# Softmax of a two-block transformer: subtraction and some high halves on VectorE, one wide exponential, four probability buffers

### What is the reference?

```python
# block 1 (L0), block 2 (L1) differ in heads, rotation and norms
sim = einsum('bhnd,bhmd->bhnm', q, k) * DH ** (-0.5)
a = softmax(sim, axis=-1)
o = einsum('bhnm,bhmd->bhnd', a, v)          # 256 keys in self-, 120 in cross-attention
x = o @ wo + bo + x
...
h = gelu(norm(x) @ w1 + b1)
x = h @ w2 + b2 + x
```

### Which lines change?

In ca1 VectorE subtracts the maximum while it moves the scores from PSUM to the f32 buffer (D), ScalarE then takes one exponential over all 480 numbers in place with a constant bias, and the next scores wait for D instead of E. In sa1 every other high half is made by VectorE (HV). There are four f32 buffers (prob) instead of three; v32 now shares the memory of t2[1]. In sa0 and ca0 the shift N is made by ScalarE. The planner's lengths are altered to match, and it orders the steps anew.

```diff
 P_SCALE = 1024.0
 QK = 8
 PATIENCE = 0.2
+NE, NPH, NPT = 4, 4, 8
 CHUNK = 1024
 
 
...
         self.rope = DH == 64
         self.small = DH == 16
         self.vbias = self.small and not cross
+        self.diff = self.small and cross
+        self.shift = "ACT" if self.rope else "DVE"
         if self.att:
             self.DH = DH
             self.NK = NC if cross else N
...
 
         return (2 * q, 2 * q + 1) if self.cross else (q,)
 
+    def high(self, i):
+
+        return ("DVE", "HV") if self.vbias and i % 2 else ("ACT", "HA")
+
     def units(self, q, j):
 
         if self.rope:
...
                        "V": 0.65 if cross and not rope else 1.35, "OT": 0.3, "F1": 1.35, "MOD": 1.7,
                        "WO": 1.35 if rope or not att else 0.7, "S": {64: (2.0, 3.4), 16: (1.0, 1.7)}[st.DH][cross]
                        if att else 0, "AV": (0.5 if cross else 0.95) if rope else 1.5},
-        "DVE": lambda: {"W": 1.4, "LN": 1.3, "LX": 1.1, "CN": 0.6, "CX": 0.5, "LNT_out": 0.7, "CT_out": 0.6,
+        "DVE": lambda: {"W": 1.4, "LN": 1.3, "LX": 1.4, "CN": 0.6, "CX": 0.5, "LNT_out": 0.75, "CT_out": 0.75,
                         "CP_out": 0.45, "Q_out": 1.4, "K_out": 1.4, "V_raw": 0.85,
-                        "V_out": 1.5 if att and st.vbias else 0.7 if rope else 0.45, "M": 0.68, "N": 0.2,
-                        "NO": 0.7 if rope else 0.8, "OT_out": 0.42, "F1_out": 0.75, "WO_out": 0.7,
+                        "V_out": 0.84 if att and st.vbias else 0.7 if rope else 0.45, "M": 0.68, "N": 0.27,
+                        "D": 0.68, "HV": 0.55,
+                        "NO": 0.68 if rope else 0.76, "OT_out": 0.42, "F1_out": 0.75, "WO_out": 0.7,
                         "MOD_out": 0.5, "COEF": 0.9},
         "ACT": lambda: {"W": 1.07, "LNT_out": 1.85, "CT_out": 1.5, "CP_out": 1.15, "Q_out": 0.95,
                         "K_out": 1.7 if cross else 2.4, "V_out": 0.85 if att and st.vbias else 0.6 if rope else 0.45,
-                        "E": 1.4 if cross else 0.85, "H": 0.63, "OT_out": 0.4, "F1_out": 1.6},
-        "POOL": lambda: {"LN": 1.0, "CN": 0.75, "XB": 1.3, "Q_out": 1.46, "K_out": 1.46, "H": 1.16},
+                        "E": (0.62 if st.diff else 1.52) if cross else 0.96, "HA": 0.66, "N": 0.2, "OT_out": 0.4, "F1_out": 1.6},
+        "POOL": lambda: {"LN": 1.15, "CN": 0.8, "XB": 1.38, "Q_out": 1.46, "K_out": 1.46, "H": 1.16},
     }[eng]()[what]
 
 
...
                 n, s0 = o + 4 * q, self.set_at[G, 4 * q]
                 self.add("PE", "S", t, q, n - 3, (qk, "Q_out", t, st.groups(q)[-1] if st.rope else 0),
                          (qk, "K_out", t, q if st.rope else 0),
-                         *[("ACT", "E") + self.sets[s] for s in range(max(0, s0 - 4), s0)])
+                         *[("DVE" if self.sets[s][0].st.diff else "ACT", "D" if self.sets[s][0].st.diff else "E")
+                           + self.sets[s] for s in range(max(0, s0 - 4), s0)])
                 for j in range(4):
                     s, i = s0 + j, 4 * q + j
                     self.add("DVE", "M", t, i, n + j - 3, ("PE", "S", t, q))
-                    if s % 2:
-                        self.add("DVE", "N", t, i, n + j - 3, ("DVE", "M", t, i))
+                    if st.diff:
+                        self.add("DVE", "D", t, i, n + j - 3, ("DVE", "M", t, i),
+                                 ("POOL", "H") + self.sets[s - NE])
+                    elif s % 2:
+                        self.add(st.shift, "N", t, i, n + j - 3, ("DVE", "M", t, i))
                 for j in range(4):
                     s, i = s0 + j, 4 * q + j
-                    self.add("ACT", "E", t, i, n + j - 3, ("DVE", "N", t, i | 1),
-                             ("POOL", "H") + self.sets[s - 3] if s >= 3 else None)
-                    self.add("ACT", "H", t, i, n + j, ("ACT", "E", t, i),
-                             ("SP", "H") + self.sets[s - 4] if s >= 4 else None)
-                    self.add("POOL", "H", t, i, n + j, ("ACT", "H", t, i))
+                    self.add("ACT", "E", t, i, n + j - 3, ("DVE", "D", t, i) if st.diff else (st.shift, "N", t, i | 1),
+                             ("POOL", "H") + self.sets[s - NE] if s >= NE else None)
+                    self.add(*st.high(i), t, i, n + j, ("ACT", "E", t, i),
+                             ("SP", "H") + self.sets[s - NPH] if s >= NPH else None)
+                    self.add("POOL", "H", t, i, n + j, st.high(i) + (t, i))
                     self.add("SP", "H", t, i, n + j - 9, ("POOL", "H", t, i),
-                             ("PE", "AV") + self.set_read[s - 8] if s >= 8 else None)
+                             ("PE", "AV") + self.set_read[s - NPT] if s >= NPT else None)
                 for i, (tile, units) in enumerate(st.products(q)):
                     at, k = n + 4 + lead["AV"] + i, self.tile_at[G, tile]
                     need = 0 if not st.rope else (max(h_ for _j, _u, h_, _tt in units) // 8 + 1) * st.KT - 1
...
             def low_half(t, i):
 
                 s, st = set_of(t, i), t.st
-                pool.wait_ge(p_hi, s + 1)
+                if st.high(i)[0] == "DVE":
+                    pool.wait_ge(p_hi_v, nth("HV", t, i) + 1)
+                else:
+                    pool.wait_ge(p_hi, nth("HA", t, i) + 1)
                 view = lambda x: x[:, 0:st.UN * st.KT * P].rearrange("p (u n) -> p u n", u=st.UN)[:, :, 0:st.NK]
                 g.tensor_tensor(view(phl[s % NPH][:, LO, :]),
                                 prob[s % NE][:, 0:st.UN * st.NK].rearrange("p (u n) -> p u n", u=st.UN),
...
                     last.then_inc(v_hi, 1)
                 elif what == "E":
                     s = set_of(t, i)
-                    act.wait_ge(max_ready, s // 2 + 1)
-                    if s >= NE:
-                        act.wait_ge(p_lo, s - NE + 1)
-                    for u in range(st.UN):
-                        c = slice(u * st.NK, (u + 1) * st.NK)
-                        last = a.activation(prob[s % NE][:, c], ps_s[i % 4][:, c], ACT.Exp,
-                                            bias=negmax[s // 2 % 2][:, s % 2, u:u + 1])
-                    last.then_inc(e_ready, 1)
-                elif what == "H":
+                    if st.diff:
+                        act.wait_ge(d_ready, nth("D", t, i) + 1)
+                        p = prob[s % NE][:, 0:st.UN * st.NK]
+                        a.activation(p, p, ACT.Exp, bias=lnscale[:, 0:1]).then_inc(e_ready, 1)
+                    else:
+                        act.wait_ge(max_ready, s // 2 + 1)
+                        if s >= NE:
+                            act.wait_ge(p_lo, s - NE + 1)
+                        for u in range(st.UN):
+                            c = slice(u * st.NK, (u + 1) * st.NK)
+                            last = a.activation(prob[s % NE][:, c], ps_s[i % 4][:, c], ACT.Exp,
+                                                bias=negmax[s // 2 % 2][:, s % 2, u:u + 1])
+                        last.then_inc(e_ready, 1)
+                elif what == "N":
+                    s = set_of(t, i)
+                    act.wait_ge(max_raw, s + 1)
+                    a.activation(negmax[s // 2 % 2][:, :, 0:st.UN], rawmax[s // 2 % 2][:, :, 0:st.UN],
+                                 ACT.Identity, bias=lnscale[:, 0:1]).then_inc(max_ready, 1)
+                elif what == "HA":
                     s = set_of(t, i)
                     act.wait_ge(e_ready, s + 1)
                     if s >= NPH:
...
                     dve.wait_ge(max_raw, s + 1)
                     v.tensor_scalar(negmax[s // 2 % 2][:, :, 0:st.UN], rawmax[s // 2 % 2][:, :, 0:st.UN],
                                     math.log(P_SCALE), None, ALU.add).then_inc(max_ready, 1)
+                elif what == "D":
+                    s = set_of(t, i)
+                    dve.wait_ge(max_raw, s + 1)
+                    dve.wait_ge(p_lo, s - NE + 1)
+                    view = lambda x: x[:, 0:st.UN * st.NK].rearrange("p (u n) -> p u n", u=st.UN)
+                    v.tensor_tensor(view(prob[s % NE]), view(ps_s[i % 4]),
+                                    rawmax[s // 2 % 2][:, s % 2, 0:st.UN].unsqueeze(2).to_broadcast([P, st.UN, st.NK]),
+                                    ALU.add).then_inc(d_ready, 1)
+                elif what == "HV":
+                    s = set_of(t, i)
+                    dve.wait_ge(e_ready, s + 1)
+                    if s >= NPH:
+                        dve.wait_ge(pt_in[(s - NPH) % NPT], 16 * ((s - NPH) // NPT + 1))
+                    v.tensor_copy(phl[s % NPH][:, HI, :], prob[s % NE][:, :]).then_inc(p_hi_v, 1)
                 elif what == "NO":
                     n = plan.tile_at[t.G, i]
                     dve.wait_ge(av_done, nth("AV", *plan.tile_last[t.G, i]) + 1)
...
                                            lambda s, k, r: w[0:r, s, k, :], rows_)
                 elif what == "S":
                     n = nth("S", t, i)
-                    if n:
```

(19 more changed lines are left out.)

### What does the profiler show before the change?

One profiled execution on the slowest core, in us unless ns is written; L12 is line 12 of the kernel. 1 busy time (PEld: TensorE's weight loads), 2 busy tenths in 40 slices (PEclk: granted clock), 3 DMA queues, 4 the chain that ended last, 5 costly groups with the idle time before them and its releaser, 6 DMA issues.

```text
span 1372.8 us, 35023 instructions
## 1 busy us (share of the span) xinstructions
PE 1084.0 (79%) x13248; PEld 846.5 (62%) x13248; DVE 899.7 (66%) x2020; ACT 880.7 (64%) x2199; POOL 718.2 (52%) x798
## 2 busy tenths in 40 slices
PE   5787879988988888888889976656676676766898
PEld 3566657766766666666678854434554555555777
DVE  6589978888777887777665465544554465554453
ACT  3456756565565655555465587767887788778664
POOL 3656766777756655555322246554555555434220
PEclk9799999999999999999999987666676665566899
DMA  7556775665664464444421148667776767565300
GB/s 235 138 101 124 153 119 100 115 121 100 114 100 93 96 125 82 81 78 79 84 69 40 39 101 144 138 131 125 140 141 118 141 150 131 113 110 108 78 32 32
DMA packets 445687, 148.32 MB, mean 108 GB/s; under 512 B 408848, under 2 KB 442960, under 8 KB 445520
## 3 DMA queue, kind: packets, MB, share of 16 engines
q1 hardware_dynamic: 445520, 146.08, 54.9%
HBM read 32.77 MB, written 12.58 MB: 33 GB/s over the span
## 4 chain that ended last, share of the span: by engine, by line
PE 46%; DVE 17%; ACT 15%; issue 8%; POOL 8%; DMA 5%; SPq 1%; ACTq 0%; POOLq 0%; DVEq 0%
PE ps_j L1342 18%; PE ps_j L1547 13%; ACT prob L1046 7%; POOL phl L895 6%; PE ps_s L1479 6%; DVE rawmax L1280 5%; PE ps_s L1496 5%; DMA probT<-phl 3%; PE ps_o L1519 3%; DVE t L1211 2%; ACT phl L1055 2%; ACT t L1084 2%; DVE t L1210 2%; DVE xhat L1170 1%; DVE oT L1308 1%
## 5 line engine op out<-in xcount | busy, mean ns | idle before, releaser
L895 POOL TENSOR_TENSOR phl<-prob,phl 128x512 f16<-128x512 f32 (+1 forms) x384 | 437.2, 1161 | 324.9 <-ACT phl L1055 324.4
L1046 ACT ACTIVATE prob<-ps_s,negmax 128x256 f32<-128x256 f32 (+1 forms) x1024 | 340.6, 430 | 178.3 <-DVE negmax L1286 156.4
L1280 DVE TENSOR_REDUCE rawmax<-ps_s 128x2 f32<-128x512 f32 (+1 forms) x384 | 246.7, 671 | 139.5 <-PE ps_s L1496 106.2
L1342 PE MATMUL ps_j<-hT,wsplit 128*128 128x256 f16 x2208 | 295.4, 291 | 29.3 <-ACT t L1084 8.5
L1342 PEld LDWEIGHTS ps_j<-hT,wsplit 128*128 128x128 f16 x2208 | 220.0, 104 | 88.2 <-ACT t L1084 12.8
L1519 PE MATMUL ps_o<-vaug,probT 128*128 128x65 f16 (+3 forms) x4608 | 171.1, 185 | 77.5 <-DMA probT<-phl 63.0
L1055 ACT ACTIVATE phl<-prob 128x512 f16<-128x512 f32 (+1 forms) x384 | 226.2, 653 | 1.5
L1519 PEld LDWEIGHTS ps_o<-vaug,probT 128*128 128x128 f16 (+1 forms) x4608 | 158.9, 100 | 99.5 <-DMA probT<-phl 66.2
L1547 PE MATMUL ps_j<-wsplit,oT 128*128 128x256 f16 x1344 | 172.0, 290 | 22.3 <-DVE oT L1308 19.1
L1547 PEld LDWEIGHTS ps_j<-wsplit,oT 128*128 128x128 f16 x1344 | 135.7, 103 | 52.7 <-DVE oT L1308 17.5
L859 POOL TENSOR_TENSOR yt<-xt,rowsb 128x512 f32<-128x512 f32 x48 | 66.4, 1384 | 138.3 <-DMA x_after_ca<-yt 54.6
(11 more groups left out here) (110 smaller groups left out, 1410.7 us busy)
## 6 DMA issues: line engine op xcount, KB each, us to landing
probT<-phl SPq DMA_TRANSPOSE x384, 3.3
x_after_sa<-yt SPq DMA_DIRECT2D x16, 256.0 KB, 2.3
xt<-x_after_sa SPq DMA_DIRECT2D x16, 256.0 KB, 2.9
x_after_ca<-yt SPq DMA_DIRECT2D x16, 256.0 KB, 2.4
xt<-x_after_ca SPq DMA_DIRECT2D x16, 256.0 KB, 2.7
xt<-in_x SPq DMA_DIRECT2D x8, 256.0 KB, 2.9
wload<-in_L_xcond_sa_wkv SPq DMA_DIRECT2D x4, 512.0 KB, 4.2
x_after_ff<-yt SPq DMA_DIRECT2D x8, 256.0 KB, 2.1
```

What stands on the lines that cost most here:

```text
L895: g.tensor_tensor(view(phl[s % NPH][:, LO, :]), prob[s % NE][:, 0:st.UN * st.NK].rearrange("p (u n) -> p u n", u=st.UN), view(phl[s % NPH] ...
L1046: last = a.activation(prob[s % NE][:, c], ps_s[i % 4][:, c], ACT.Exp, bias=negmax[s // 2 % 2][:, s % 2, u:u + 1])
L1280: v.tensor_reduce(raw[:, s % 2, 0:st.UN], ps_s[i % 4][:, 0:st.UN * st.NK].rearrange("p (u n) -> p u n", u=st.UN), AX_X, ALU.max, negate=Tr ...
L1342: last = te.matmul(ps_out, lhsT(a_, k, r), rhs(b_, k, r), start=(n == 0), stop=(n == len(todo) - 1))
```

### How fast was the old version?

| | |
|---|---|
| time, median of 3 runs | 1379.62 us (1376.67 to 1381.85) |
| profiled execution | 1374.56 us, span 1372.8 us |
| PE / PEld | 1084.0 us (79%) / 846.5 us (62%) |
| VectorE (DVE) | 899.7 us (66%) |
| ScalarE (ACT) | 880.7 us (64%) |
| GpSimd (POOL) | 718.2 us (52%) |

### What was expected?

The prediction took ScalarE to bound the last attention, ScalarE to be busiest in the third, and PE in the first two. Its sum was 1379.6 - 35 - 15 - 5 = 1325 us, range 1290 to 1362.

### Did it help?

Run time went down by 4.1%.

The kernel takes 1321.04 us (1320.38 to 1322.31, 4 runs) against 1378.14 us for the kernel before beside it: ratio 0.9585, 95% interval 0.9559 to 0.9612. The profiled execution has a span of 1319.4 us.

A forecast was written before the change was run, and what follows sets the result against it.

The forecast's parts named there:

- The last attention: Last attention: one exponential instead of four saves ScalarE 57 us, VectorE has room for the subtraction; about 35 us reach the end.
- The third attention: Third attention: every other high half leaves ScalarE, a fourth f32 buffer loosens waits, transposes then set the pace; 15 us gained.
- 42 us off ScalarE: Third attention: moving every other high half to VectorE relieves ScalarE of 64 x 0.65 us, 42 us.
- The first two attentions: First two attentions: 96 shifts leave VectorE while PE is the busiest engine; 5 us gained.
- PE is the busiest engine there; I count 5 us: First two attentions: with PE the busiest engine, moving 96 shifts off VectorE gains only 5 us.
- The 429 ns: First two attentions: time that each of the 96 shifts was said to take on VectorE.
- The strongest way to the slower side: VectorE copies and subtractions slow beside GpSimd's low halves, sets queue: 0.3 us more per set, 1437 us; slower had 0.06.

### Why the time came out as forecast, and which terms of the sum did not

The forecast was 1325 us, 35 us of the gain in the last attention, 15 in the third and 5 in the first two. Measured were 1321.04 us against 1378.14 before, 57 us. The total is close in part by luck, as errors offset each other: in the profiled executions the third attention got 7.4 us instead of 15, the first two 15.8 instead of 5, and the feed-forward stages, for which nothing was counted, ran 5.4 us longer.

The main cause of the gain is threefold: one wide exponential after VectorE's subtraction in the last attention, the shift of the maxima on ScalarE in the first two, and the fourth f32 buffer. Each was shown by undoing it alone, together with the order that the planner then makes. With the four exponentials per set back and the subtraction gone from the last attention the kernel took 1342.93 us (21.9 more), with the shift of the maxima back on VectorE in the first two attentions 1340.87 us (19.8 more), and with three f32 buffers 1345.37 us (24.3 more). One part of the change works against it: with all high halves of the third attention on ScalarE the kernel took 1302.85 us (18.2 less). The planner's new lengths may be another: alone they made the kernel before 21.9 us slower, but no run shows what they cost in the changed kernel. The five do not add up to the 57 us. As an order by itself can be worth as much as any of the parts, how much of each belongs to the operation and how much to the order within its stage is not separated.

**The last attention: right in size and in the engine.** The step was that four exponentials of 1.54 us a set become one of about 0.65, that VectorE's subtraction takes 0.68 and fits, and that 35 of 57 us reach the end. The wide exponential took 690 ns, the subtraction 656, and the stage went from 179.6 to 143.9 us, 35.7 less; 4.5 us of that came back in the feed-forward stage behind it. Of the 35.7, 24.2 went back with the four exponentials and 7.1 with three buffers, so some of what had been put down to ScalarE probably came from the buffer. Letting the next scores wait for the exponential again cost this stage 7.1 us, but the whole kernel only 3.6, with overlapping intervals. VectorE had room, but little is left: 122.62 of 143 us. TensorE's granted clock in the stage rose too, from a mean of 0.66 to 0.77, and its busy time fell from 123.37 us in 179.5 to 104.87 in 143.9; with the four exponentials back the clock was 0.72. Whether the clock brought some of the gain or only followed the shorter waits, no run shows. The busy times of the whole stage, before and after (the first figure behind the five engines is the granted clock, 1.0 for 2.4 GHz and 0.5 for 1.2):

```profile
1109.60:1289.10 179.50, 123.37 (x1643) 98.19 (x1640) 95.58 (x231) 142.78 (x418) 81.87 (x84) 0.66 0.61 120
```

```profile
1087.30:1231.20 143.90, 104.87 (x1554) 83.36 (x1551) 123.02 (x251) 110.30 (x230) 79.70 (x80) 0.77 0.75 143
```

**The third attention: wrong in its mechanism.** The step that failed is that every other high half moves, "42 us off ScalarE", counted as a gain, with transposes setting the pace after it: 15 us in all, with the fourth buffer. ScalarE did lose the work, 234.71 of 308 us busy before and 197.16 of 301 after, but the move cost time: without it the stage is 10.8 us shorter, though ScalarE is then busy for 225.13 of 286 us. VectorE takes its list in order, and a high half on it waits for an exponential (18.5 us) or for a transpose to free its output (16.1 us). Behind it in the list stand maxima and shifts for which the next exponentials wait: ScalarE waited 54.4 us for that shift with the move, 38.7 without, 30.7 in the kernel before. That the move cost the time is shown by the run; how much of it is this blocking, how much the copies' own 38.6 us on VectorE (some 12 of them more than 63 median copies of 428 ns, an estimate) and how much the order was not separated. The stage's own gain probably came from the fourth buffer, whose removal cost 12.0 us there. The DMA share went up from 0.78 to 0.80 when the copies were taken back and the stage shortened, so transposes were not its limit. The kernel before in this stage (800 to 1108 us), its busy times and ScalarE's wait for the shift:

```profile
800.00:1108.00 308.00, 204.41 (x2667) 150.34 (x2665) 159.09 (x374) 234.71 (x565) 170.59 (x160) 0.68 0.73 134
```

```profile
ACT prob L1046 <- DVE negmax L1286: 30.7, 24, 4.3
```

**The first two attentions: right direction, a third of the size.** The step mis-sized was "PE is the busiest engine there; I count 5 us". The two stages gained 15.8 us together, and with the shift put back on VectorE alone the whole kernel took 19.8 us more (in its profile 16.2 in the first stage and 10.0 in the second). TensorE was the busiest by 3 us only, 322.85 of 380 us in the first attention against VectorE's 319.88, and a busy share of 0.85 did not mean that it was the limit: ScalarE waited 89.1 us of the 380 for the shift, and that chain (maximum, shift, exponential, halves) feeds TensorE's next products. The kernel before, 60 to 440 us:

```profile
60.00:440.00 380.00, 322.85 (x4168) 249.72 (x4168) 319.88 (x684) 231.63 (x544) 263.34 (x298) 0.98 0.63 113
```

```profile
ACT prob L1046 <- DVE negmax L1286: 89.1, 30, 8.0
```

The 429 ns that the forecast gave to all 96 shifts belong to the first attention alone: its 64 took 404 ns on average in the whole stage, the 32 of the second 215 ns.

**The strongest way to the slower side** was that VectorE's work slows down beside GpSimd and queues. Part of it came true: the shift in the third attention went from 172 to 318 ns, and the high halves took 613 ns on average where the shortest took 411. The shift was as slow (336 ns) with no high half on VectorE, so those copies did not slow it. In the changed kernel 19 of the 62 shifts of the third attention took over 280 ns, where 2 of 66 did before (800 to 1108 us), and each of them ended together with a GpSimd instruction. The subtraction, which reads PSUM, held 647 to 659 ns, and the loss by the copies was outweighed by the gains of the rest.

**A term that was left out** is the new order. The lengths alone cost the kernel before 21.9 us; the forecast gave them no price. Why that order is worse was isolated in part only. In its first attention ScalarE waited 117.6 us for the shift (in 390 us), against 89.1 (in 380), and the shift took 558 ns instead of 420, as 39 of 64 shifts instead of 28 waited beside a GpSimd instruction.

### What carries over to other kernels?

Price a move between in-order engines by what stands behind it in the new engine's list, not by the work that the old engine loses: the copies that left the busiest engine (42 us) made the kernel 18.2 us slower, and the trace shows them waiting 34.7 us for exponentials and transposes ahead of the maxima that the next exponentials need. A tiny operation on the way between two engines can be worth more than its busy time: moving 96 shifts, busy for 25.9 us in the first attention and 6.9 in the second, was worth 19.8 us, in stages where TensorE seemed to be the limit. Undo the parts one by one before keeping a change: here one part of a faster kernel cost 18.2 us, where the whole had gained 57.

### What did the runs show of the hardware?

Some VectorE operations whose operands all lie in SBUF wait out a GpSimd instruction that runs beside them; those that read PSUM held their time here. The spread of two lines (min/median/max ns), the shift in the kernel before in sa0 (60 to 440 us) and the high half in the changed kernel in sa1:

```profile
L1286 DVE TENSOR_SCALAR negmax<-rawmax x64: 153/224/1190, 66.3 to 431.1; 128x4 f32<-128x4 f32 x60, 128x8 f32<-128x8 f32 x4
```

```profile
L1334 DVE CAST phl<-prob x63: 411/428/1382, 785.4 to 1067.0; 128x512 f16<-128x512 f32 x63
```

The maximum out of PSUM, in the same stretch of the kernel before as the shift, ranged only from 641 to 692 ns. One of the long shifts on the timeline of VectorE, and what GpSimd did meanwhile:

```profile
198.21 1.19 DVE L1286 TENSOR_SCALAR negmax<-rawmax 128x4 f32<-128x4 f32 x1
199.32 0.68 DVE L1210 TENSOR_TENSOR t<-ps_j,ropesb 128x512 f32<-128x512 f32 x1
```

```profile
195.99 3.38 POOL L895 TENSOR_TENSOR phl<-prob,phl 128x512 f16<-128x512 f32 x3
```

The shift of four numbers ends as GpSimd's third low half does, at 199.4 us, and takes 1.19 us, about as long as one low half (3.38 / 3 = 1.13 us). It is one of many: of the 64 shifts in this stretch 28 took over 280 ns, and every one of them ended within 0.03 us of the end of a GpSimd instruction, while the 18 with no GpSimd instruction beside them took at most 171 ns. Of the 63 copies in sa1, 21 took over 600 ns, and each ended 0.28 to 0.29 us after the end of the low half that was running when it started; the 31 with no GpSimd instruction beside them took at most 429 ns. Not every operation on SBUF alone is held up: the 96 BATCH_NORM_STATS2 of the kernel before took 397 to 428 ns throughout. On ScalarE the same shift took 282 to 356 ns, so its move took the wait away too. The Trainium skill (GPSIMD Engine Reference, 1. Specifications) says that GpSimd shares its SBUF interfaces with VectorE, with contention for VectorE instructions in a 2-port perf mode or with two SBUF inputs. These rows agree that VectorE instructions contend with GpSimd, with 1190 ns against 153 for the shift and 1382 against 411 for the copy. Which mode these operations ran in, no run here shows.
